# DVE's order inside a slot: u's aggregates and y ahead of two low parts, those ahead of the scores

## The diff under test

DVE's order in steps 2 and 3 of a slot, from the second unit on. Before: u's statistics, low part of chunk 1, u's aggregates; y, scores, y's statistics, low part of chunk 2, y's aggregates. After: u's statistics, u's aggregates; y, low part of chunk 1, low part of chunk 2, scores, y's statistics, y's aggregates. No instruction is added or taken away, and the semaphores count as before.

```diff
--- before.py
+++ after.py
@@ -352,6 +352,7 @@
         MEASURE_STEP = {j: (j, 7) for j in MEASURED_IN}
         MEASURE_STEP[-BEFORE], MEASURE_STEP[1 - BEFORE] = (1 - BEFORE, 2), (2 - BEFORE, 3)
         MASK_AT = {(-3, 5): Unit(0), (-1, 4): Unit(1), (-1, 7): Unit(2)}
+        BEHIND_Y = (2, 3)
         MEASURED_AT = {step: MEASURED_IN[j] for j, step in MEASURE_STEP.items()}
 
         def program(body):
@@ -831,6 +832,11 @@
                 nc.vector.scalar_tensor_tensor(out=lab_halves[low, :], in0=lab_step[low, :], scalar=SL / 2, in1=lab_hi[low, :],
                                                op0=ALU.mult, op1=ALU.subtract).then_inc(wl_ready, 1)
 
+            def low_part(u, chunk):
+                dve.wait_ge(act_hi_ready, u.done(C, chunk + 1))
+                nc.vector.scalar_tensor_tensor(out=act_lo[:, chunk % RING, :], in0=ps_h[(u.j * C + chunk) % HELD][:, :], scalar=SA,
+                                               in1=act_hi[:, chunk % RING, :], op0=ALU.mult, op1=ALU.subtract).then_inc(act_lo_ready, 1)
+
             def statistics(ln, of, done):
                 for r in range(R):
                     nc.vector.bn_stats(stats[:, ln, r, :], of[:, r, :]).then_inc(done, 1)
@@ -889,6 +895,9 @@
                             nc.vector.scalar_tensor_tensor(out=y[:, 2 * i:2 * i + 2, :], in0=ps_f[i][:, :, :], scalar=1.0 / (SA * SW),
                                                            in1=hb[v.j % 2][:, 2 * i:2 * i + 2, :], op0=ALU.mult,
                                                            op1=ALU.add).then_inc(y_ready, 1)
+                    if tail_step and now.there():
+                        for step in BEHIND_Y:
+                            low_part(now, step - 1)
                     if c == (6 if j == -1 else 3) and s.there():
 
                         dve.wait_ge(spread, s.done(1, 1))
@@ -982,12 +991,10 @@
                     if entry_step:
                         dve.wait_ge(in_stats, coming.group() * R + R)
 
-                    of, chunk = (v, C - 1) if c == 0 else (now, c - 1)
-                    if of.there():
-                        dve.wait_ge(act_hi_ready, of.done(C, chunk + 1))
-                        nc.vector.scalar_tensor_tensor(out=act_lo[:, chunk % RING, :], in0=ps_h[(of.j * C + chunk) % HELD][:, :], scalar=SA,
-                                                       in1=act_hi[:, chunk % RING, :], op0=ALU.mult,
-                                                       op1=ALU.subtract).then_inc(act_lo_ready, 1)
+                    if c == 0 and v.there():
+                        low_part(v, C - 1)
+                    if c > 0 and now.there() and not (v.there() and c in BEHIND_Y):
+                        low_part(now, c - 1)
                     if tail_step:
                         aggregate(LN_Y, y_mv, v.done(R, R), y_var)
                     if mix_step:
```

## The computation

```python
for l in range(3):
    si = x @ attn_w[l, :d]; sj = x @ attn_w[l, d:]
    scores = si[:, :, None] + sj[:, None, :] + attn_b[l]
    scores = jnp.where(scores >= 0, scores, 0.2 * scores)
    scores = jnp.where(mask, scores, -jnp.inf)
    attn = jax.nn.softmax(scores, axis=-1)
    agg = jnp.einsum('bij,bjd->bid', attn, x)
    h = layernorm(x + agg, g1[l], beta1[l])
    ff = jax.nn.gelu(h @ W1[l] + b1[l], approximate=False) @ W2[l] + b2[l]
    x = layernorm(h + ff, g2[l], beta2[l])
```

## Baseline

| | us |
|---|---|
| median of 3 runs | 1344.66 (1342.86 to 1345.52) |
| the profiled execution: time | 1343.69 |
| its span | 1341.8 |
| PE busy | 1276.4 (95%) |
| DVE busy | 1117.5 (83%) |
| ACT busy | 1062.1 (79%) |
| POOL busy | 869.1 (65%) |

### Profiler output for the unedited kernel

The page is one execution under the profiler, slowest core; times in us unless marked ns, Lnnn a source line. Parts: engine busy times, 40 slices in busy tenths (PEclk is TensorE's granted clock), DMA queues, the critical chain, the costliest instruction groups (busy, mean ns, idle before and its releaser), DMA issues.

```text
span 1341.8 us, 25110 instructions
## 1 busy us (share of the span) xinstructions
PE 1276.4 (95%) x8496; PEld 889.4 (66%) x8496; DVE 1117.5 (83%) x3242; ACT 1062.1 (79%) x1735; POOL 869.1 (65%) x1153
## 2 busy tenths in 40 slices
PE   5999999989999999999999999999999999999996
PEld 5676666656666667676676766767676676766664
DVE  6788888887988889888888888889888878888755
ACT  3677877878788878887888788878978887688884
POOL 2446766766676757666767666767665766567783
PEclk9999999999999999999999999999999999999998
DMA  8211211303223231140323114132230311121133
GB/s 278 41 48 32 37 48 32 77 17 71 59 33 90 49 72 36 30 93 17 72 52 69 39 17 100 24 72 56 46 78 17 65 40 32 32 46 27 40 87 102
DMA packets 177679, 76.28 MB, mean 57 GB/s; under 512 B 146128, under 2 KB 173840, under 8 KB 177552
## 3 DMA queue, kind: packets, MB, share of 16 engines
q1 hardware_dynamic: 177552, 74.69, 24.9%
HBM read 32.72 MB, written 8.39 MB: 31 GB/s over the span
## 4 chain that ended last, share of the span: by engine, by line
PE 47%; DVE 21%; ACT 20%; issue 9%; POOL 2%; DMA 1%; SPq 0%; ACTq 0%; POOLq 0%; DVEq 0%
PE ps_h L1046 18%; PE ps_f L1059 18%; DVE dots_junk L863 6%; ACT ps_h L692 5%; DVE act_lo L988 4%; PE ps_a L1101 4%; ACT y L741 4%; ACT L692 2%; ACT L736 2%; DVE stats L881 2%; ACT act_hi L696 2%; PE ps_a L1146 2%; PE ps_t L1084 2%; PE ps_a L1114 1%; DVE stats L836 1%
## 5 line engine op out<-in xcount | busy, mean ns | idle before, releaser
L1046 PE MATMUL ps_h<-ht,w_hi 128*128 128x512 f16 x1536 | 459.2, 381 | 19.3 <-DVE act_lo L988 16.2
L1059 PE MATMUL ps_f<-w_hi,act_hi 128*128 128x256 f16 x1536 | 418.9, 273 | 14.1 <-DVE y L889 14.1
L1059 PE MATMUL ps_f<-w_lo,act_hi 128*128 128x256 f16 x1536 | 418.8, 273 | 0.0
L1059 PE MATMUL ps_f<-w_hi,act_lo 128*128 128x256 f16 x1536 | 418.8, 273 | 0.0
L692 ACT ACTIVATE ps_h<-ps_h,b_f 128x512 f32<-128x512 f32 x384 | 251.2, 654 | 177.3 <-PE ps_h L1046 176.3
L988 DVE SCALAR_TENSOR_TENSOR act_lo<-ps_h,act_hi 128x512 f16<-128x512 f32 x384 | 263.4, 686 | 137.8 <-ACT act_hi L696 133.9
L1046 PE MATMUL ps_h<-ht,w_lo 128*128 128x512 f16 x768 | 292.1, 380 | 0.0
L542 POOL TENSOR_TENSOR rstd<-var,half 128x4 f32<-128x4 f32 x128 | 147.4, 1151 | 165.5 <-DVE neg_mean L846 158.8
L696 ACT ACTIVATE act_hi<-ps_h 128x512 f16<-128x512 f32 x384 | 229.3, 597 | 12.1
L1046 PEld LDWEIGHTS ps_h<-ht,w_hi 128*128 128x128 f16 x1536 | 147.6, 98 | 134.3 <-DVE act_lo L988 24.6
L1059 PEld LDWEIGHTS ps_f<-w_hi,act_hi 128*128 128x128 f16 x1536 | 150.4, 98 | 69.2 <-issue 22.9
(11 more groups left out here) (106 smaller groups left out, 1929.5 us busy)
## 6 DMA issues: line engine op xcount, KB each, us to landing
x_in<-in_x SPq DMA_DIRECT2D x16, 512.0 KB, 4.7
stage<-in_x SPq DMA_DIRECT2D x16, 512.0 KB, 4.4
out<-stage SPq DMA_DIRECT2D x32, 256.0 KB, 2.2
stage<-in_w SPq DMA_DIRECT2D x6, 1024.0 KB, 7.9
adjt_in<-in_adj_t SPq DMA_DIRECT2D x32, 128.0 KB, 2.9
adj_in<-in_adj SPq DMA_DIRECT2D x16, 128.0 KB, 2.6
attn_r<-in_attn_w SPq DMA_DIRECT2D x1, 768.0 KB, 5.0
ht<-h_hi SPq DMA_TRANSPOSE x48, 3.1
```

What stands on the lines that cost most here:

```text
L1046: mm = nc.tensor.matmul(ps_h[(v.j * C + c) % HELD][:, :], a[:, v.p, k, c * P:(c + 1) * P], ht[v.j % 2][:, b, :, k, :], start=(k == 0 and n ...
L1059: mm = nc.tensor.matmul(ps_f[r // 2][:, r % 2, :], a[:, c % RING, r * P:(r + 1) * P], b[:, v.p, c, :], start=(c == 0 and r % 2 == 0 and n ...
```

## On the chip

The edit saved 0.69% of the run time.

| | before | after |
|---|---|---|
| median, us | 1345.09 (1342.86 to 1346.41, 4 runs) | 1334.32 (1333.72 to 1335.84, 4 runs) |
| ratio of the runs, 95% interval | | 0.9931 (0.9916 to 0.9946) |
| span of the profiled execution, us | 1341.8 | 1332.0 |
| DVE busy, us | 1117.5 | 1105.4 |

The account below looks back on a forecast made before the run. Late groups of three slots: PE bounds two, DVE's queue the third; early slots: a chain of waits from DVE over POOL through ACT. Gains of 6.9 and 0.5 us: 1344.7 - 7.4 = 1337.3 us; predicted 1337.5, range 1333 to 1343.5.

Parts of the forecast that it names:

- the early slots: About 95 to 390 us: low part 1 leaves the chain from u's statistics to ACT's h, each turn 0.69 us shorter.
- ten turns: ACT's ten waits for POOL's shift, 18.6 us in all, in the early slots: forecast to give 6.9 us.
- The late groups of three slots: From about 330 us, PE bounds two slots and DVE's queue the third; shrunken PE waits move to low part 3: nothing expected.
- The term for ACT's three late waits for the shift: Three later waits, 2.4 us in all, under 1 us each, often no chain through them: say 0.5 us.
- The way to the other side: Where DVE idled ahead of y (21 times), low part 1 adds 0.69 us ahead of low part 3: 1351 us; slower 0.05.

## Looking back

### Why the prediction was right, and where it was not

**What shortens the kernel.** The prediction named the early slots, where the chain of waits goes from u's statistics on DVE over the aggregates to POOL's rstd and shift, to ACT's h, and on through ACT. It said that the low part of chunk 1 leaves this chain. This is the main cause, and it is shown: ten such slots gave 5.8 of the 9.8 us between the two traces. With u's aggregates alone moved ahead of that low part the kernel took 1336.2 us against 1345.9, ratio 0.9931, the same ratio as the whole change. With the low part of chunk 2 alone moved it stayed at 0.9994.

**What a turn gives.** A turn is one slot in which this chain is the critical one. It was put at the low part's 0.69 us. It is 0.58 us. The mechanism was right and the size off: the distance from the end of u's statistics to ACT's h went from 2.68 to 2.09 us, because the low part's recorded length overlaps the next DVE instruction.

**How many turns, and the clock.** The prediction took ten turns, from ACT's ten waits for the shift in 90 to 400 us, for 6.9 us. The count was right: behind exactly these ten slots the starts of u's statistics draw apart by 0.57 to 0.59 us, 5.8 us in all. Another 1.66 us was not foreseen and did not come of the low part leaving the chain, as ACT had no wait for the shift in that slot. In one slot, the one with number 10, the kernel before met TensorE's lower clock: its mixing product took 3.23 us instead of 1.99, and from the product's start to PE's next first product it was 4.82 us instead of 3.15, with PE busy throughout. With the aggregates alone moved, and with the change only up to slot 13, that stretch took 3.14 us and this slot gained 1.63 and 1.62 us where its neighbours gained 0.58; with the low part of chunk 2 alone moved, where the dip was there, it took 4.81 us and the slot gained nothing. Why the dip is at this place in two of the five traces and not in the others stays open. With the change only up to slot 13 the kernel took 1338.7 us against 1345.9, ratio 0.9945, 7.4 us.

**The late groups of three slots.** The prediction said that DVE's row of work decides there, that a permutation inside it gives nothing, and that what PE no longer waits for y it waits for low part 3. That holds nearly: in one such slot PE's wait for y went from 0.99 to 0.40 us, its wait for low part 2 from 0.61 us to none, its wait for low part 3 from 0.32 to 1.59 us, and 0.11 us was gained. But nothing was forecast, and between slots 20 and 43 it comes to 0.83 us; with the aggregates alone moved, or the change only up to slot 13, this stretch lost 0.2 us. The whole change took PE's wait for y from 14.1 to 4.7 us in total, and this 9.4 us is not the 9.3 us gained, however close they are: with u's aggregates alone moved, PE still waited 10.2 us for y, and the ratio was the same.

**The other late gain.** The term for ACT's three late waits for the shift was 0.5 us, as they had "under 1 us of wait each". That reads the rows slightly wrong, since they are 0.34, 0.97 and 1.10 us, and the term was mis-sized: the two traces draw apart by 2.3 us more after slot 14. The three waits stand at 453, 1196 and 1246 us before, one slot ahead of slots 16, 44 and 46, which gain 0.44, 0.23 and 0.58 us, 1.25 us together. With the aggregates alone moved the same slots gain 0.44, 0.24 and 0.57 us; with the change only up to slot 13 they gain nothing (0.03 to 0.05 us lost at each). So these three turns were on the chain in full or in part. The other 1.1 us is 0.48 us at slot 18 and the small steps of the groups of three. The 0.48 us begins in slot 16: its low part 3 stands at 486.43 us before and 478.10 us after, 8.33 us earlier, where the slot had begun 7.94 us earlier. DVE's instructions have other lengths there, where the prediction took them as fixed. Timelines of before and after (POOL's hb and rstd beside DVE's leaky and r_lo):

```profile
479.38 3.19 POOL L586 TENSOR_TENSOR hb<-h,g_r 128x256 f32<-128x256 f32 x4
...
480.06 1.01 DVE L901 SCALAR_TENSOR_TENSOR leaky<-score 128x256 f32<-128x256 f32 x1
...
484.75 1.76 DVE L930 TENSOR_TENSOR r_lo<-stage,r_hi 128x1024 f16<-128x1024 f32 x1
...
485.39 2.00 POOL L542 TENSOR_TENSOR rstd<-var,half 128x4 f32<-128x4 f32 x1
```

```profile
473.67 0.42 DVE L910 SCALAR_TENSOR_TENSOR leaky<-score 128x256 f32<-128x256 f32 x1
473.70 3.25 POOL L591 TENSOR_TENSOR hb<-hb,c_r 128x256 f32<-128x256 f32 x4
...
476.97 1.21 DVE L939 TENSOR_TENSOR r_lo<-stage,r_hi 128x1024 f16<-128x1024 f32 x1
...
477.13 1.92 POOL L543 TENSOR_TENSOR rstd<-var,half 128x4 f32<-128x4 f32 x1 [0.18 <-DVE neg_mean L852]
```

leaky went from 1.01 to 0.42 us and r_lo from 1.76 to 1.21 us, which together is more than the 0.48 us gained, as DVE waited 0.86 us for PE ahead of y in this slot after the change and not at all before. Both take two inputs from SBUF, and before, leaky ran inside POOL's work on hb. The Trainium skill, "SBUF — State Buffer", section "Who interferes with whom", says that a DVE instruction with two inputs in SBUF contends with a GpSimd instruction that reads SBUF. The rows of before fit that rule; but after, leaky also ran beside POOL's hb, from 473.67 us, 0.03 us ahead of it, and took 0.42 us, so running beside it does not by itself say which length comes. No run here takes POOL's work away, so for this case it is argued and not shown.

**The way to the other side.** It was that DVE, idle ahead of y, would lose the gap in which it did the low part of chunk 1, with up to 14 us of delay (the recorded 1351 us is a slip: 1344.7 + 14 - 7 is 1351.7). DVE's idle time ahead of y did grow, from 21.0 us in 21 times to 35.9 us in 28. In total PE did not wait more: its waits for low parts at the first product went from 24.6 to 20.6 us at its weight loads and from 16.2 to 16.0 us at the matmuls. Behind 400 us they did rise, at the matmuls from 7.7 to 12.7 us, while PE's waits for y fell there from 8.9 to 3.4 us, and the kernel lost nothing in that part.

**The sum.** 7.4 us were forecast; 9.3 us came by the ratio and 9.8 us by the spans. Of the 9.8 us, 5.8 us are early turns (forecast 6.9), 1.7 us is the clock (not forecast) and 2.3 us came late (forecast 0.5). That the total came as near as it did is in part luck: the early term was 1.1 us too large, and the two others were 3.5 us too small. By the medians of these runs, 1345.09 to 1334.32, it is 10.8 us; the runs of the kernel before spread over 3.5 us.

### What to carry to other kernels

In an engine's queue, put what another engine is waiting for ahead of what nobody waits for yet: a low part of 0.69 us that had slack stood ahead of four small aggregates that started a chain over three engines, and moving the aggregates ahead of it paid 0.58 us in each slot where that chain was the critical one. Read the chain of waits stage by stage before counting such slots. A reorder inside a row of work that one engine does without a gap mostly moves the waits behind it (0.11 us gained in one such slot); a wait that shrinks in the totals (9.4 us of PE's for y here) proves nothing about the time.

### What the runs showed of the hardware

- TensorE's clock made one product cost 3.23 instead of 1.99 us, and the product with the matmuls behind it, up to the next first product, 4.82 instead of 3.15 us. In slot 10 the idle time ahead of it was 2.44 us before and 2.84 us with low part 2 alone moved, and both show the lower clock there; it was 2.03, 1.87 and 2.05 us in the changed kernel, with the aggregates alone and with the early slots alone, and these three show full clock there. But all five traces have a dip somewhere in 276 to 287 us or 306 to 313 us, and the one of the changed kernel (0.72 in 276 to 282 us) shows in no step of time. Nor does the length of an idle time alone say whether a dip comes: in the kernel before, 2.96 us of idle time ahead of 281.27 us left the clock full (1.00 in 282 to 287 us), and 2.44 us ahead of 306.81 us did not.
- The same DVE instruction had two lengths within one kernel: leaky between 0.42 and 1.15 us in the changed kernel, r_lo 1.21 us in one slot and 1.76 us in another. That POOL's work at that moment is the cause was not tested.
- DVE's busy time fell by 12.1 us though it has the same instructions, against 9.8 us of span. Part of this is in how overlapping instructions are recorded: two low parts back to back stand as 1.28 us, and one alone as 0.69 us; all low parts together fell from 263.4 to 258.8 us.
